# A third set of expert rows, and products whose result nobody reads ahead of four stretches

## The edit

Three sets of rows and slots replace two, each with its own semaphore; the buffer `in_cos` moves into memory that is free after the tables. In the last routes of both stages and ahead of both expert passes and of the space stage TensorE runs products that nobody reads, and the ranks of the last pair but one go ahead of the last pair's transposition in the space stage.

```diff
+SETS = 3
...
-        self.rows = [sb(f"rows{i}", 2, 2, ROW) for i in range(2)]
+        self.rows = [sb(f"rows{i}", 2, 2, ROW) for i in range(SETS)]
...
-        self.slots = [sb(f"slots{i}", 4, dt=U32) for i in range(2)]
+        self.slots = [sb(f"slots{i}", 4, dt=U32) for i in range(SETS)]
...
-    def scattered(self, par):
-        return (self.s.scattered0, self.s.scattered1)[par]
+    def scattered(self, n):
+        return self.s.scattered[n.k % SETS]
+
+    def wait_rows_free(self, eng, n):
+        wait(eng, self.scattered(n), n.k // SETS * 64)
...
     def vector_normed(self, dve, n):
         wait(dve, self.s.rstd, n.k + 1)
-        wait(dve, self.scattered(n.par), n.k_half * 64)
+        self.wait_rows_free(dve, n)
...
     def rows_there(self, eng, last):
 
-        for par in range(2):
-            eng.wait_ge(self.scattered(par), 64 * (last.k + 1) // 2)
+        for j, scattered in enumerate(self.s.scattered):
+            eng.wait_ge(scattered, 64 * len(range(j, last.k + 1, SETS)))
...
         tensor_late(pe, m, s, loads)
-        r.tensor(pe, LAST)
+        keep_busy(pe, m, e_ps, 4)
+        r.tensor_transposed(pe, LAST)
+        r.tensor_logits(pe, LAST)
+        keep_busy(pe, m, e_ps, 4)
+        r.tensor_ranks(pe, LAST)
         tensor_late_products(pe, m, s)
...
+        keep_busy(pe, m, m.bank[4], (28, 34)[turn])
         pe.wait_ge(late.late_act, 5)
         transposed(NTILE * turn, 0, 0)
...
-    in_cos = sb("in_cos", B, 2, C)
...
+    in_cos = free[6].rearrange("s (b u t) -> s b u t", b=B, u=2)
...
+        keep_busy(pe, m, m.bank[4], 26)
         x_transposed(FIRST2)
         into(FIRST2)
         over_pairs(body, NPAIR)
+        r.tensor_ranks(pe, LAST2.step(-1))
+        keep_busy(pe, m, m.bank[4], 6)
         r.tensor_transposed(pe, LAST2)
-        r.tensor_ranks(pe, LAST2.step(-1))
         r.tensor_logits(pe, LAST2)
+        keep_busy(pe, m, m.bank[4], 4)
         r.tensor_ranks(pe, LAST2)
```

More of the change, by code:

```diff
@@ L476, in __init__ @@
             semaphores(ctx, nc, prefix, "rank_ps place moved picked slot_f slots")
-        self.s.scattered0, self.s.scattered1, self.s.plan = \
-            semaphores(ctx, nc, prefix, "scattered0 scattered1 plan")
+        self.s.scattered = semaphores(ctx, nc, prefix, "scattered0 scattered1 scattered2")
+        (self.s.plan,) = semaphores(ctx, nc, prefix, "plan")
         self.s.marks, self.s.rstd_log, self.s.shift = semaphores(ctx, nc, prefix, "marks rstd_log shift")
@@ L550, in vector_normed @@
         wait(dve, self.s.rstd, n.k + 1)
-        wait(dve, self.scattered(n.par), n.k_half * 64)
+        self.wait_rows_free(dve, n)
         for u in range(2):
-            self.nc.vector.tensor_scalar(self.rows[n.par][:, u, :, 0:D],
+            self.nc.vector.tensor_scalar(self.rows[n.k % SETS][:, u, :, 0:D],
                                          chunk_rows(self.m, n, u).unsqueeze(1).to_broadcast([P, 2, D]),
@@ L556, in vector_normed @@
         ids = self.m.c["ids"][:, bass.ds(n.n * 4, 4)].rearrange("p (u k) -> p u k", u=2)
-        self.nc.vector.tensor_copy(self.rows[n.par][:, :, :, D], ids).then_inc(self.s.xn, 1)
+        self.nc.vector.tensor_copy(self.rows[n.k % SETS][:, :, :, D], ids).then_inc(self.s.xn, 1)
     def x_bank(self, n):
@@ L570, in scalar_normed @@
         scalar_shift(nc, act, ln, s.shift, n.n + 1)
-        wait(act, self.scattered(n.par), n.k_half * 64)
+        self.wait_rows_free(act, n)
         for u in range(2):
-            nc.scalar.activation(self.rows[n.par][:, u, :, 0:D],
+            nc.scalar.activation(self.rows[n.k % SETS][:, u, :, 0:D],
                                  chunk_rows(self.m, n, u).unsqueeze(1).to_broadcast([P, 2, D]),
@@ L576, in scalar_normed @@
         ids = self.m.c["ids"][:, bass.ds(n.n * 4, 4)].rearrange("p (u k) -> p u k", u=2)
-        nc.scalar.copy(self.rows[n.par][:, :, :, D], ids).then_inc(s.xn, 1)
+        nc.scalar.copy(self.rows[n.k % SETS][:, :, :, D], ids).then_inc(s.xn, 1)
     def tensor_transposed(self, pe, n):
@@ L583, in tensor_transposed @@
         for u in range(2):
-            mm = pe.transpose(to[:, P * u:P * u + P], self.rows[n.par][:, u, 0, 0:D], m.c["ident"])
+            mm = pe.transpose(to[:, P * u:P * u + P], self.rows[n.k % SETS][:, u, 0, 0:D], m.c["ident"])
         mm.then_inc(s.x_t_ps, 1)
@@ L690, in gate @@
     def gate(self, n, k):
-        return self.rows[n.par][:, :, k, D + 1]
+        return self.rows[n.k % SETS][:, :, k, D + 1]
     def gate_first(self, dve, n):
@@ L732, in slots_out @@
         wait(dve, self.s.slot_f, n.k + 1)
-        self.nc.vector.tensor_copy(self.slots[n.par][:], self.slot_f[:]).then_inc(self.s.slots, 1)
+        self.nc.vector.tensor_copy(self.slots[n.k % SETS][:], self.slot_f[:]).then_inc(self.s.slots, 1)
     def gpsimd_scatter(self, pool, n, rows_out):
@@ L739, in gpsimd_scatter @@
                 self.nc.gpsimd.indirect_dma_start(
-                    rows_out[:, :], bass.IndirectOffsetOnAxis(ap=self.slots[n.par][:, 2 * u + k:2 * u + k + 1], axis=0),
-                    self.rows[n.par][:, u, k, :], None).then_inc(self.scattered(n.par), 16)
+                    rows_out[:, :], bass.IndirectOffsetOnAxis(ap=self.slots[n.k % SETS][:, 2 * u + k:2 * u + k + 1], axis=0),
+                    self.rows[n.k % SETS][:, u, k, :], None).then_inc(self.scattered(n), 16)
     def rows_there(self, eng, last):
-        for par in range(2):
-            eng.wait_ge(self.scattered(par), 64 * (last.k + 1) // 2)
+        for j, scattered in enumerate(self.s.scattered):
+            eng.wait_ge(scattered, 64 * len(range(j, last.k + 1, SETS)))
         eng.wait_ge(self.s.tails_out, 16 * E * (last.k + 1) // NPAIR)
```

## The computation

```python
x = x + attention(layernorm(x), ...)      # gated slot attention, 4 heads, 64 slots
x = x + ffn(layernorm(x), ...)            # 8 experts, top 2, 128 -> 512 -> 128
x = x + state_space(layernorm(x), ...)    # 64 complex states, a recurrence over time
x = x + ffn(layernorm(x), ...)            # the same experts once more

def ffn(x, router_w, router_b, W1, b1, W2, b2):
    logits = x @ router_w + router_b
    scores, idx = top_k(logits, 2)
    gates = softmax(scores)
    # sum over the chosen experts e: gate_e * (relu(x @ W1[e] + b1[e]) @ W2[e] + b2[e])
```

## Where the time went without the edit

| | before |
|---|---|
| median of 3 runs | 510.06 us (507.22 to 510.45) |
| the profiled execution | 509.09 us, its span 507.2 us |
| mean granted clock of TensorE | 0.839 |
| TensorE matmul, busy | 388.7 us, 77% of the span |
| VectorE, busy | 353.2 us, 70% |
| ScalarE, busy | 247.9 us, 49% |
| GpSimd, busy | 181.5 us, 36% |
| GpSimd indirect DMAs of the routes (L739) | 64 of 976 ns each |

### Profiler output for the unedited kernel

How to read it: one execution, slowest core, us unless ns; L and a number is a source line. 1 busy time by engine, 2 the same in 40 slices (tenths; PEclk the granted TensorE clock), 3 DMA queues, 4 the chain that set the end, 5 groups by cost and what they waited for, 6 DMA issues and landing times.

```text
span 507.2 us, 12680 instructions
## 1 busy us (share of the span) xinstructions
PE 388.7 (77%) x3381; PEld 335.9 (66%) x3381; DVE 353.2 (70%) x1509; ACT 247.9 (49%) x696; POOL 181.5 (36%) x235
## 2 busy tenths in 40 slices
PE   0499899999999975189999937768763259999950
PEld 0287677787877854179999934556553249999940
DVE  3437888888888845648988945866653628889844
ACT  1447375484573722146777714544422037777720
POOL 4699400330311306305545530034443505455440
PEclk9979999999999977569999985765555569999985
DMA  7970000000000001212222223000100212222218
GB/s 162 292 173 2 1 1 2 22 23 2 24 12 13 22 1 37 68 50 63 74 63 73 62 82 110 2 22 21 33 27 28 78 39 70 63 77 68 68 38 241
DMA packets 41050, 29.30 MB, mean 58 GB/s; under 512 B 5936, under 2 KB 37456, under 8 KB 41008
## 3 DMA queue, kind: packets, MB, share of 16 engines
q1 hardware_dynamic: 30336, 16.66, 12.7%
q0 software_dynamic: 4544, 9.38, 5.5%
q10 hardware_dynamic: 6128, 2.76, 2.0%
HBM read 16.23 MB, written 12.55 MB: 57 GB/s over the span
## 4 chain that ended last, share of the span: by engine, by line
PE 62%; DVE 9%; issue 9%; DMA 8%; ACT 6%; POOL 4%; DVEq 0%; ACTq 0%; SPq 0%; POOLq 0%
PE banks L1587 14%; PE banks L1597 13%; POOL expert_inputs L739 4%; DMA expert_inputs<-ro_rows,ro_slots 4%; PE banks L977 3%; PE banks L893 3%; PE banks L969 2%; PE banks L1010 2%; PE banks L1020 2%; PE banks L1579 2%; PE banks L430 2%; DMA x_rows<-in_L_attn_a_x_dram 2%; DMA results<-expert_results 2%; PE banks L1000 2%; PE banks L929 2%
## 5 line engine op out<-in xcount | busy, mean ns | idle before, releaser
L739 POOL DMA_INDIRECT expert_inputs<-ro_rows,ro_slots x64 | 62.4, 976 | 200.4 <-DVE ro_slots L733 185.4
L1566 POOL DMA_INDIRECT expert_results<-ex_y,ex_to x78 | 75.5, 968 | 96.8 <-DVE ex_y L1643 85.9
L1587 PE MATMUL banks<-ex_x_t,ex_w_of_tile 128*128 128x128 f32 x624 | 86.3, 283 | 1.4 <-ACT ex_x_t L1674 1.4
L1597 PE MATMUL banks<-ex_w_of_tile,ex_h 128*128 128x128 f32 x624 | 83.5, 277 | 0.9 <-DVE ex_h L1624 0.9
L1587 PEld LDWEIGHTS banks<-ex_x_t,ex_w_of_tile 128*128 128x128 f32 x624 | 79.2, 199 | 2.8 <-ACT ex_x_t L1674 2.8
L1597 PEld LDWEIGHTS banks<-ex_w_of_tile,ex_h 128*128 128x128 f32 x624 | 76.7, 194 | 1.3 <-issue 1.2
L1678 ACT COPY ex_w_of_tile<-w 128x512 f32 x78 | 48.2, 619 | 15.5 <-DVE plan L788 15.5
L1624 DVE TENSOR_SCALAR ex_h<-banks,b 128x128 f32<-128x128 f32 x156 | 46.8, 340 | 8.0 <-PE banks L1587 7.7
L1686 ACT ACTIVATE ex_h<-banks,b 128x128 f32<-128x128 f32 x156 | 48.4, 361 | 2.3 <-PE banks L1587 2.3
L1674 ACT COPY ex_x_t<-banks 128x128 f32<-128x128 f32 x78 | 20.8, 266 | 53.5 <-PE banks L1579 53.5
L1579 PE MATMUL banks<-const,ex_x_in 128*128 128x128 f32 x78 | 22.1, 283 | 23.7 <-issue 12.7
(11 more groups left out here) (260 smaller groups left out, 860.4 us busy)
## 6 DMA issues: line engine op xcount, KB each, us to landing
ex_x_in<-expert_inputs SPq DMA_DIRECT2D x78, 65.0 KB
w<-in_L_ffn_W_dram SPq DMA_DIRECT2D x1, 2048.0 KB, 9.2
w<-in_L_ffn_W_dram SPq DMA_DIRECT2D x8, 256.0 KB, 7.2
results<-expert_results SPq DMA_DIRECT2D x6, 256.0 KB, 4.1
expert_results<-ex_y,ex_to POOLq DMA_INDIRECT x78
expert_inputs<-zero_rows SPq DMA_DIRECT2D x2, 520.0 KB, 8.8
expert_inputs<-ro_rows,ro_slots POOLq DMA_INDIRECT x64, 2.3
results<-expert_results SPq DMA_DIRECT2D x2, 512.0 KB, 5.8
```

Source lines behind the costliest of these rows:

```text
L739: self.nc.gpsimd.indirect_dma_start(rows_out[:, :], bass.IndirectOffsetOnAxis(ap=self.slots[n.par][:, 2 * u + k:2 * u + k + 1], axis=0), s ...
L1566: nc.gpsimd.indirect_dma_start(rows_out[:, :], bass.IndirectOffsetOnAxis(ap=to[j][:], axis=0), y[j][:], None).then_inc(stored[j], 16)
L1587: mm = pe.matmul(h_ps[j % 2][f // 2][:, P * (f % 2):P * (f % 2) + P], w1[j % GROUP][:, P * f:P * f + P], x_t[j % 2][:], start=True, stop=True)
L1597: mm = pe.matmul(y_ps[j % 2][:, 0:D], h[j % 2][:, f, :], w2[j][:, D * f:D * f + D], start=(f == 0), stop=(f == FB - 1))
```

## Forecast, written ahead of the run

The prediction took the space stage from about 328 us to be bound by a ring of waits through two sets of expert rows; gains of 17 + 2 + 3 + 2 = 24 us gave 486 us, between 477 and 496 us.

## On the chip

Run time went down by 3.8%.

| | before | after |
|---|---|---|
| median | 509.06 us (4 runs, 507.22 to 510.45) | 489.51 us (4 runs, 487.17 to 491.54) |
| ratio to before, 95% interval | | 0.9617 (0.956 to 0.9673) |
| the profiled execution, its span | 509.09 us, 507.2 us | 491.54 us, 489.6 us |
| mean granted clock of TensorE | 0.839 | 0.923 |
| TensorE busy | 388.7 us | 421.3 us |

What follows compares the result with a forecast made beforehand.

Steps and rivals of the forecast that it cites:

- The ring's term: Space stage, six rounds from 328 to 393 us: a third set of expert rows cuts 10.8 to 7.9 us each, 17 us.
- The ranks ahead of the last transposition: End of the space stage: ranks placed before the last transposition clear GpSimd before the last scatter, about 2 us gained.
- the unread products ahead of the space stage: Start of the space stage: first transposition, 0.69 us at half clock, halves with seven us of work behind it, 3 us gained.
- The expert passes: Both expert passes: about 3 us gained each, fillings overrun pauses by 1 to 2 us or 4; 2 us counted together.
- The rival that all fillings run at half clock: All three fillings: 75 us of products in 34.6 us of pauses, 531 us; chance 0.03 of slower by over 1%.

## Looking back

### Why the prediction was right on the time, and where its sum was off

**The main cause was named and measured.** The third set of expert rows brought nearly all of the gain. The forecast said that the third set of expert rows, not the clock, would bring most of the gain: with two sets, the rows of a pair wait for the scatter of the pair two back to land, TensorE's transposition waits for the rows, the ranks of the next scatter stand behind that transposition, and so each round of the space stage holds a whole scatter. With three sets and none of the new unread products the kernel took 489.93 us, 0.965 of before (0.962 to 0.968), as fast as the whole change at 489.51 us; with all of the products and only two sets it took 505.04 us, 0.9959. That this ring of waits was the reason was shown by making the scatter 1.0 us later by idle work on GpSimd: with two sets the six rounds grew from 64.71 to 71.06 us, 1.06 us each, and with three they did not grow (46.95 against 47.96 us). The Trainium skill, "DMA: Bandwidth & Descriptors", section "Anatomy of one DMA — SWDGE (gpsimd) path", says that a DMA from GpSimd has a fixed cost of about 2.0 us, most of it the confirmation that the data landed. This trace is near it, with 2.28 to 2.73 us from the start of a pair's fourth issue to the landing; the third set let other rounds run in that time.

**The ring's term had the right size, in part by luck.** The forecast took a round from 10.8 to 7.9 us, 17 us in six rounds: VectorE's work of 0.68 of an 11 us round, 7.5 us, with gaps of 0.4 us. With three sets alone the six rounds went from 64.71 to 47.96 us, 16.8 us, 8.0 us each; in the changed kernel to 49.91 us, 14.8 us. But the share of 0.68 was read from a window of 12.7 us, longer than a round. Over the six rounds before the change VectorE was busy 37.20 of 64.71 us, 0.57; in the first five rounds of the changed kernel it worked 6.7 us a round and was idle for 1.1 us. The work was taken too large and the gaps too small, and the two slips cancel. Nor is it shown that VectorE by itself sets the new round, as the forecast said. In the chain of waits over those five rounds 18.7 us are TensorE's and 9.9 us VectorE's. With three sets alone the first of the six rounds took 8.57 us, all at half clock and with TensorE busy for 8.51 of them, and one at a clock of 0.79 took 7.69 us. So TensorE's clock may have a part in the new round; no run separates it from VectorE's work.

**The ranks ahead of the last transposition: 2 us forecast, 0.7 us seen.** From the last pair's transposition to the first load of an expert tile it was 15.51 us before (393.35 to 408.86), 15.53 us with three sets and the old order, and 14.78 us in the changed kernel. Part of that 0.7 us may be the clock or the products that put that transposition off: with the new order but without the products in the route it was 15.01 us, 0.5 us less. No run moved the ranks alone.

**The step that failed was to count the unread products ahead of the space stage as 3 us gained.** It took the half-clock time of the first seven us and halved it. The traces gave 1.25 us by the third transposition, 8.66 us from the first with the 26 products against 9.91 us without them. In the first 9.5 us of the stage TensorE was busy for only 5.79 us at a clock of 0.96, against 8.35 us at 0.56; most of what it saved became waits for other engines, such as one of 2.53 us for ScalarE ahead of that third transposition. Whether the gain lasts is open. After it the clock fell to 0.73 in the changed kernel's trace, but stayed at 1.00 in that of the kernel without the products in the last routes; over the stretch to the last pair but one, the two traces took 58.69 and 57.13 us, and three traces without the 26 took 57.79 to 59.36 us. In that stage TensorE waits for other engines in every round, and the granted clock went back and forth between its two levels, 1.2 and 2.4 GHz, whatever it was at the start. The Trainium skill, "TensorE: Matmul & The Clock Gate", section "HAM oscillation — how this bites in real kernels", describes a loop that loses the full clock at each wait for a DMA and begins the next stretch slow. This trace agrees only in that the clock swings, 0.74 in the mean of five rounds: the transposition of expert rows right behind a wait of 1.25 us ran at the full clock (0.44 us), while three others with no wait ahead of them took 0.62 to 0.64 us.

**A cost was left out of the sum: the products inside the last routes.** They stand between steps that other steps wait for: four and four in the attention stage, six and four in the space stage. In the attention stage, from the last work of attention to the first expert tile it was 22.29 us with them, 19.07 us before and 19.06 us with three sets alone: 3.2 us lost. In the space stage the last pair's rows were ready at 374.4 us, and the six products at half clock held TensorE until 376.64 us: 2.2 us lost. They give a part back: without them the fillings that follow start at a lower clock, the 28 take 13.94 us in place of 12.25 us and the 34 take 17.25 us in place of 14.92 us, and hold the expert passes up. From the last work of attention to the first expert tile it was then 21.58 us, only 0.7 us less, and the whole kernel took 490.83 us, 0.9664 of before, not distinguishable from the whole change.

**The expert passes came out near the forecast.** It said 3 us gained in each and overruns of 1 to 2 us, 2 us net. The changed kernel gained 2.9 us from the first tile to the space stage (90.24 to 87.38), of which the kernel with three sets alone had 1.1 us by itself, and 1.6 us in the second pass. The 28 products ended with the arrival of the first tile; the 34 held the second pass up by about 1.6 us.

**The sum.** The four terms, 17 + 2 + 3 + 2, gave 24 us; measured were 19.5 us. The ring gave its 17 (by the medians 17.4 us, 507.36 to 489.93), the products nearly nothing net: what they won in clock in the passes they lost in the routes and by the overrun. Behind the end of attention the trace of the changed kernel took 292.4 us, those with three sets and no new products 289.5 and 291.7 us. The rival that all fillings run at half clock and make the kernel 531 us did not come: 28 took 12.25 us, because the eight products in the route before them had kept the clock. Even without these, the 28 took 13.94 us and the 34 took 17.25 us, where twice the full-clock times would be 25 and 30 us: the clock rose while they ran. What is left open is whether the products are worth a us or two or none: the whole change has 0.9617, the third set alone 0.965, and the intervals overlap.

### What to carry to other kernels

When a buffer is written, sent out by a slow transfer and written again, follow the whole loop of waits, the order of each engine's queue included: its length divided by the number of rounds that it may span is the least time of a round, whatever the engines' busy shares say. Here the ring of 10.7 us spanned one round with two buffers and two rounds with three, because the ranks of a pair stand behind the transposition of the next pair. The next limit gives the size of the gain; read an engine's work from windows that hold whole rounds, and look at the chain of waits for who shares the limit with it. Unread products that keep TensorE's clock up belong only where no other engine waits for what stands behind them, and only as many as the pause holds at the clock they meet. Ahead of the space stage, in which TensorE waits every round, they won 1.25 us at the start, and no run shows whether that lasts to its end.

### What the runs showed of the hardware beyond that

Idle work of 1.53 us on GpSimd ahead of an indirect DMA put the DMA off by only 1.0 us: without it the DMA began 0.78 us after the slots were written (352.73 to 353.51 us). How much of that start-up overlaps with other work was not tried. The last work of the attention stage also moved between profiled executions of kernels with the same steps up to there: it started from 196.8 to 200.0 us in the five with three sets, and from 196.1 to 202.2 us in the three with two, which is more than all the unread products are worth; single traces can't be compared to better than that across this stage.
